# From y to the heads' scores: tile by tile instead of drained stages, with scores from h4, masks on ScalarE, and row sums inverted by node

**Trace summary.** How to read it: one execution, slowest core, us unless ns; L and a number is a source line. 1 busy time by engine, 2 the same in 40 slices (tenths; PEclk the granted TensorE clock), 3 DMA queues, 4 the chain that set the end, 5 groups by cost and what they waited for, 6 DMA issues and landing times.

```text
span 1893.1 us, 13329 instructions
## 1 busy us (share of the span) xinstructions
PE 1364.6 (72%) x3769; PEld 642.3 (34%) x3769; DVE 1504.5 (79%) x2038; ACT 1033.7 (55%) x1661; POOL 663.8 (35%) x489
## 2 busy tenths in 40 slices
PE   4999999879997408988999650885640009887886
PEld 2444445434443204543444320442220004343343
DVE  5445666379999999717899999996679979999963
ACT  3201225379998998137999899802310006565541
POOL 0000000046665564004566546430000009787740
PEclk9999999989998758999999875898775559998899
DMA  7502321100112000000111200001341110110101
GB/s 272 214 1 72 132 86 61 62 0 1 46 61 75 0 1 1 1 31 16 46 33 44 99 7 0 1 0 61 125 179 44 44 61 30 40 49 30 63 0 59
DMA packets 27983, 101.61 MB, mean 54 GB/s; under 512 B 3051, under 2 KB 3947, under 8 KB 27917
## 3 DMA queue, kind: packets, MB, share of 16 engines
q1 hardware_dynamic: 27916, 100.84, 15.1%
HBM read 95.04 MB, written 5.79 MB: 53 GB/s over the span
## 4 chain that ended last, share of the span: by engine, by line
DVE 50%; PE 32%; POOL 7%; issue 6%; ACT 4%; DMA 1%; DVEq 0%; ACTq 0%; SPq 0%; POOLq 0%
DVE ps L940 13%; DVE arena L940 12%; POOL arena L409 7%; DVE arena L1086 6%; PE ps L1180 6%; PE ps L1347 5%; PE ps L1253 4%; PE ps L1205 4%; PE ps L1275 3%; DVE ps L1005 2%; PE ps L1223 2%; PE ps L1314 2%; DVE arena L1146 1%; DVE arena L1120 1%; PE ps L1427 1%
## 5 line engine op out<-in xcount | busy, mean ns | idle before, releaser
L1180 PE MATMUL ps<-arena 128*128 128x512 f32 x726 | 320.4, 597 | 10.1 <-issue 3.2
L396 POOL TENSOR_SCALAR arena<-arena 128x1 f32<-128x1 f32 x192 | 184.9, 963 | 274.1 <-ACT arena L524 272.8
L524 ACT ACTIVATE arena<-arena 128x1354 bf16<-128x1354 f32 x192 | 273.5, 1424 | 9.3 <-POOL arena L390 3.3
L940 DVE SCALAR_TENSOR_TENSOR ps<-arena 128x1354 f32<-128x1354 f32 x168 | 274.0, 1631 | 0.5
L940 DVE SCALAR_TENSOR_TENSOR arena<-arena 128x1354 bf16<-128x1354 f32 x168 | 272.7, 1623 | 0.5
L532 ACT ACTIVATE arena<-arena 128x1354 bf16<-128x1354 f32 x192 | 270.8, 1410 | 0.0
L1427 PE MATMUL ps<-arena 128*128 128x512 f32 x528 | 223.9, 585 | 56.4 <-ACT arena L693 38.9
L409 POOL TENSOR_TENSOR arena<-arena 128x1354 f32<-128x1354 f32 x72 | 221.4, 3108 | 46.9 <-DVE arena L1146 46.9
L397 POOL TENSOR_SCALAR arena<-arena 128x1 f32<-128x1 f32 x192 | 229.1, 1193 | 18.6
L1347 PE MATMUL ps<-arena 128*128 128x512 f32 x484 | 224.6, 613 | 8.8 <-ACT arena L568 5.7
L1180 PEld LDWEIGHTS ps<-arena 128*128 128x128 f32 x726 | 138.4, 192 | 184.2 <-issue 176.3
(11 more groups left out here) (174 smaller groups left out, 1905.4 us busy)
## 6 DMA issues: line engine op xcount, KB each, us to landing
arena<-adjT_blocks SPq DMA_DIRECT2D x44, 704.0 KB, 4.0
arena<-score_rows SPq DMA_DIRECT2D x24, 677.0 KB, 4.3
arena<-adj_rows SPq DMA_DIRECT2D x22, 704.0 KB, 4.7
arena<-adjT_rows SPq DMA_DIRECT2D x22, 704.0 KB, 6.2
arena<-L_gnn_U SPq DMA_DIRECT2D x4, 1024.0 KB, 8.9
arena<-x SPq DMA_DIRECT2D x1, 2816.0 KB, 11.2
x_spill<-arena SPq DMA_DIRECT2D x1, 2816.0 KB, 9.1
arena<-x_spill SPq DMA_DIRECT2D x1, 2816.0 KB, 14.0
```

The costliest lines, as they stand in the source:

```text
L396: step(e.tensor_scalar(ge[:, c], signs[:, c], float(N), mid[:, c], ALU.add, ALU.mult))
L524: e.activation(ACT_SCRATCH[0], E[:, t, :], ACT.Sign, bias=mid[:, t:t + 1], accum_out=signs[:, t:t + 1]).then_inc(S["act_sum"], 1)
L940: e.scalar_tensor_tensor(out=OWN_SCRATCH[passes[0] % 2], in0=E[:, t, :], scalar=mid[:, t:t + 1], in1=E[:, t, :], op0=ALU.is_gt, op1=ALU.mu ...
L1180: last = e.matmul(acc, lhs[:, k, :], rhs[:, k, :], start=(k == 0), stop=(k == NT - 1 and not last_open))
```

**Timings so far.**

| What | Value |
| --- | --- |
| median of 3 runs | 1892.16 us (1892.05 to 1895.22) |
| the profiled execution: time, span | 1894.88 us, 1893.1 us |
| VectorE busy | 1504.5 us (79%) |
| TensorE busy | 1364.6 us (72%) |
| ScalarE busy | 1033.7 us (55%) |
| GpSimd busy | 663.8 us (35%) |
| mean granted TensorE clock | 0.875 |

**Reference program.**

```python
# L2: A = softmax over the kept logits; two steps; N = 1354 nodes, D = 512
Y = X + Z                                   # Z sums both steps' products
y = (Y - mean(Y)) * rsqrt(var(Y) + 1e-5) * gamma + beta
x = x + y
# L3: 8 heads of 64
h = maximum(layernorm(x), 0)
Wh = einsum('nf,hfd->hnd', h, W)
e_src = einsum('hnd,hd->hn', Wh, a1)
e_dst = einsum('hnd,hd->hn', Wh, a2)
e = leaky_relu(e_src[:, :, None] + e_dst[:, None, :], 0.2)
e = where(adj > 0, e, -9e15)
att = softmax(e, axis=-1)
out = elu(einsum('hnm,hmd->hnd', att, Wh))
# concatenated heads then pass a four-layer MLP; x = x + MLP
```

**Change tried.** The drained stages 7, 8 and 9 go. The layer norm of Y, y, x and its layer norm are made for groups of tiles (0 to 3, 4 to 6, 7 and 8, 9, 10); the first groups stand between VectorE's selections (`FINISH_Y`). GpSimd adds beta to x in the stage that makes h3 instead of during the last selections. TensorE folds a1 and a2 into W once (`project_scores`), so a tile's 16 scores come from h4 by a narrow product; the full projection Wh runs behind the scores. ScalarE makes both masks with Sign and Identity, the first during the selections, the second during the maxima. In the heads' stage, the sums of the first three pairs go to HBM, come back as 128 x 22 values by node, are inverted, go out again and are broadcast into `inv`; the last pair keeps the wide reciprocal. `dmax` is unrolled, and has 10 scratch rows, one of them in PSUM.

```diff
...
+            e.wait_ge(S["p4_product"], NT)
...
+            for t in range(NT):
+                two_back(e, S["mask_sign"], t)
+                e.dma_start(mask_raw[t % 2], ins["adj_rows"][t * P:(t + 1) * P, :]).then_inc(S[f"row{t % 2}_in"], 16)
+            e.wait_ge(S["pt_turned"], 2 * NT)
+
+            def load_mask_t(t):
+                if t >= 2:
+                    e.wait_ge(S["mask_sign"], NT + t - 1)
+                e.dma_start(PT[t % 2], ins["adjT_rows"][t * P:(t + 1) * P, :]).then_inc(S[f"row{t % 2}_in"], 16)
+            load_mask_t(0)
+            load_mask_t(1)
...
+            def inverse_rows(pair):
+                mine = rows_dram[2 * pair:2 * pair + 2, :]
+                e.wait_ge(S["pads_ready"], 5)
+                e.wait_ge(S["head_kept"], 12 * (pair + 1))
+                for u in range(2):
+                    e.dma_start(mine[u:u + 1, :], QKT[u * HD:u * HD + 1, :]).then_inc(S["sums_out"], 16)
+                e.wait_ge(S["sums_out"], 48 * pair + 32)
+                e.dma_start(by_node, mine.rearrange("u (p k) -> p u k", k=NT)).then_inc(S["sums_in"], 16)
+                e.wait_ge(S["inverses"], pair + 1)
+                e.dma_start(mine.rearrange("u (p k) -> p u k", k=NT), by_node).then_inc(S["sums_out"], 16)
+                e.wait_ge(S["sums_out"], 48 * (pair + 1))
+                if pair:
+                    e.wait_ge(S["enc_ready"], pair)
+                for u in range(2):
+                    e.dma_start(inv[u * HD:(u + 1) * HD, :], mine[u:u + 1, 0:N].to_broadcast([HD, N])).then_inc(S["inv_in"], 16)
...
+            e.wait_ge(S["beta_in"], 16)
+            for t in range(NT):
+                e.wait_ge(S["h3_ready"], t + 1)
+                e.tensor_tensor(out=F[0][:, t, :], in0=F[0][:, t, :], in1=beta_b, op=ALU.add).then_inc(S["x_beta"], 1)
...
+            def mask_signs(t):
+                e.wait_ge(S[f"row{t % 2}_in"], ROWS_AGAIN[t % 2] + 16 * (t // 2 + 1))
+                e.wait_ge(S["keep_ready"], NT + (704 * (t + 1) - 1) // N + 1)
+                e.activation(mneg[:, t, :], mask_raw[t % 2], ACT.Sign).then_inc(S["mask_sign"], 1)
+
+            def mask_far(t):
+                e.wait_ge(S["mask_sign"], t + 1)
+                e.activation(mneg[:, t, :], mneg[:, t, :], ACT.Identity, scale=-FAR, bias=far).then_inc(S["mask_done"], 1)
+
...
+            def masks(first, last):
+                mask_signs(first)
+                for t in range(first + 1, last):
+                    mask_signs(t)
+                    mask_far(t - 1)
+                mask_far(last - 1)
+
+            def h4(group, first, last):
+                e.wait_ge(S["ln_affine"], group + 2)
+                for t in range(first, last):
+                    e.activation(F[1][:, t, :], F[0][:, t, :], ACT.Relu, scale=col(lna, t), bias=col(lnb, t)).then_inc(S["h4_ready"], 1)
+
+            def keep_h4(t):
                 e.wait_ge(S["h4_turned"], t + 1)
-                two_back(e, S["wh_done"], t)
-                e.activation(HT[b], bank(2 + b), ACT.Copy).then_inc(S["h4_copied"], 1)
-                if not isinstance(t, int) or t < NT - 1:
-                    h4(t + 1, 1 - b)
+                e.activation(F[1][:, t, :], bank(t % 2), ACT.Copy).then_inc(S["h4_copied"], 1)
+
...
+            masks(0, 4)
+            turned(1, 6)
+            root_of(4, 0)
+            masks(4, 7)
+            turned(1, 7)
+            masks(7, 10)
+            turned(1, 8)
+            root_of(4, 0)
+            root_of(3, 4)
+            masks(10, NT)
+            turned(1, 9)
+            h4(0, 0, 4)
+            for t in LATE_TURNS:
+                keep_h4(t)
+            keep_scores(0, 4)
+            turned(1, 10)
+            root_of(3, 4)
+            root_of(2, 7)
+            h4(1, 4, 7)
+            root_of(2, 7)
+            root_of(1, 9)
+            h4(2, 7, 9)
+            keep_h4(4)
+            keep_h4(5)
+            keep_h4(6)
+            root_of(1, 9)
+            keep_h4(7)
+            root_of(1, 10)
+            h4(3, 9, 10)
+            keep_h4(8)
+            root_of(1, 10)
+            keep_h4(9)
+            keep_scores(4, 10)
+            h4(4, 10, NT)
+            keep_h4(10)
+            keep_scores(10, NT)
             e.wait_ge(S["ed_turned"], 1)
-            e.activation(QKT[0:8, :], ps[0:8, 4 * 512:4 * 512 + NP], ACT.Copy).then_inc(S["ed_row"], 1)
-            e.wait_ge(S["ed_row"], 1)
-            end_stage(e, 9)
+            e.activation(QKT[0:8, :], ps[0:8, 1536:1536 + NP], ACT.Copy).then_inc(S["ed_row"], 1)
+            mask_t_signs(0)
+            for t in range(1, NT):
+                mask_t_signs(t)
+                keep_wh(t - 1)
+                mask_t_far(t - 1)
...
+            def variances(first, last):
+                for t in range(first, last):
+                    mark(e.bn_aggr(out=mean_var[:, t, :], in_=stats[:, t, :]))
+                e.wait_ge(S["link"], chain[0])
+                ts(rad[:, first:last], mean_var[:, first:last, 1], 0.25, 0.25 * EPS, ALU.mult, ALU.add).then_inc(S["sqrt_in"], 1)
+
+            def inverse_deviations(first, last):
+                r, q, dst = root[:, first:last], rad[:, first:last], lna[:, first:last]
+                roots[0] += 1
+                e.wait_ge(S["sqrt_out"], roots[0])
+                link(e.reciprocal(dst, r))
+                link(e.tensor_tensor(out=dst, in0=dst, in1=q, op=ALU.mult))
+                link(e.tensor_tensor(out=dst, in0=dst, in1=r, op=ALU.add))
+                link(e.reciprocal(dst, dst))
+
+            def y_begin(first, last):
+                e.wait_ge(S["ln_stats"], NT + last)
+                variances(first, last)
+
+            def y_end(first, last):
+                inverse_deviations(first, last)
+                e.wait_ge(S["gam_in"], 16)
+                for t in range(first, last):
+                    mark(e.scalar_tensor_tensor(out=F[0][:, t, :], in0=F[0][:, t, :], scalar=mean_var[:, t, 0:1], in1=gamma_b,
+                                                op0=ALU.subtract, op1=ALU.mult))
+                e.wait_ge(S["link"], chain[0])
+                e.wait_ge(S["x_back"], 16)
+                for t in range(first, last):
+                    e.scalar_tensor_tensor(out=F[0][:, t, :], in0=F[0][:, t, :], scalar=col(lna, t), in1=F[1][:, t, :],
+                                           op0=ALU.mult, op1=ALU.add).then_inc(S["x3_ready"], 1)
+
+            def x3_begin(first, last):
+                e.wait_ge(S["x3_ready"], last)
+                for t in range(first, last):
+                    mark(e.bn_stats(out=stats[:, t, :], in_=F[0][:, t, :]))
+                e.wait_ge(S["link"], chain[0])
+                variances(first, last)
+
+            def x3_end(first, last):
+                inverse_deviations(first, last)
+                e.scalar_tensor_tensor(out=lnb[:, first:last], in0=mean_var[:, first:last, 0], scalar=-1.0, in1=lna[:, first:last],
+                                       op0=ALU.mult, op1=ALU.mult).then_inc(S["ln_affine"], 1)
...
+            def at_6():
+                y_begin(0, 4)
+
+            def at_7():
+                y_end(0, 4)
+
+            def at_8():
+                x3_begin(0, 4)
+                y_begin(4, 7)
+
+            def at_9():
+                x3_end(0, 4)
+                y_end(4, 7)
+
+            FINISH_Y = {6: at_6, 7: at_7, 8: at_8, 9: at_9}
...
+                for t in OWN_ROWS:
+                    select_rows(s, (t,))
+                    if s and t in FINISH_Y:
+                        FINISH_Y[t]()
                 end_lead(s, 1)
...
+                for t in LEAD_ROWS[s][1]:
+                    select_rows(s, (t,))
+                    if s and t in FINISH_Y:
+                        FINISH_Y[t]()
+            x3_begin(4, 7)
+            y_begin(7, 9)
+            x3_end(4, 7)
+            y_end(7, 9)
+            x3_begin(7, 9)
+            add_attention(9)
+            y_begin(9, 10)
+            x3_end(7, 9)
+            y_end(9, 10)
+            x3_begin(9, 10)
+            add_attention(10)
+            y_begin(10, NT)
+            x3_end(9, 10)
+            y_end(10, NT)
+            x3_begin(10, NT)
+            x3_end(10, NT)
...
             def invert(pair):
+                e.wait_ge(S["sums_in"], 16 * (pair + 1))
+                e.reciprocal(by_node, by_node).then_inc(S["inverses"], 1)
+
+            def divide(pair):
+
+                e.wait_ge(S["inv_in"], 32 * (pair + 1))
+                e.tensor_tensor(out=heads2, in0=heads2, in1=inv, op=ALU.mult).then_inc(S["ev_b"], 1)
+                clip(pair)
...
-            FINISH = {(0, 6): invert, (0, 9): divide, (1, 0): elu}
+            FINISH = {(0, 5): invert, (0, 9): divide, (1, 0): elu}
             for h in range(HEADS):
                 head(h)
-            for finish_pair in (invert, divide, elu):
+            for finish_pair in (divide_last, elu):
...
+            def project_scores():
+                e.wait_ge(S["wcat_in"], 48)
```

(145 more changed lines are left out.)

100 lines of the change are left out of this document (39 added, 61 removed).

**Effect.** Faster: a run takes 4.5% less time than it did.

The changed kernel takes 1808.45 us, the median of four runs (1805.43 to 1810.09), against 1893.69 us before in the same comparison: a ratio of 0.9548, interval 0.953 to 0.9566, so 85.2 us less. The profiled execution of after took 1805.43 us, the fastest of its four, so differences between the two traces come out some 4 us larger than the medians' difference.

What follows compares the result with a forecast made beforehand. The prediction took a serial path of 121.7 us, from the last selection to the first head's maxima, as the bound. Saving 66 us there and 15 us in the heads' stage gave 1892 - 66 - 15 = 1811 us, range 1795 to 1835.

Steps and rivals of the forecast that it cites:

- the stretch ahead of the heads' maxima: From the last selection to the first head's maxima: 121.7 us becomes roughly 14 + 41.5 = 55.5, about 66 us saved.
- the heads' row sums: Heads' stage: row sums inverted by node, removing the 8.61 us reciprocal for three pairs; 5 us saved per pair, 15 in all.
- The tail behind the last selection: VectorE work and the row's transfer left between the last selection and the first maxima: 41.5 us.
- VectorE's passes beside the last attention product: Behind the last selection: VectorE passes for tiles 4 to 9, which hide the last attention product, about 22 us.
- the last tile's y: Behind the last selection: VectorE passes for tile 10, 7 us.
- its turn, scores and row copy: Behind the last selection, after tile 10's passes: that tile's turn, scores and the row copy, 6 us.
- the row's way through HBM: Ahead of the maxima: from the row's store to the first maximum, the same 6.5 us as before.
- The growth of the selections: Groups of y moved between VectorE's selections: an estimated 19 us added, less some 5 us, roughly 14.
- relief from GpSimd: In the selections: some 5 us less because GpSimd's eleven beta additions no longer run beside them.
- the row sums' way through HBM: Heads' stage: row sums cross HBM twice, and VectorE waits some 6 us for the first crossing at slot 5.
- GpSimd's stalls in a pair: Heads' stage: a 69.0 us pair has 18 GpSimd additions at 2.99 us needing 53.8; 15.2 us are stalls.
- The feared way to the other side: ScalarE's order and early scores regrow the tail, VectorE waits out four row transfers per pair: about 1905 us; slower, chance 0.03.

**Why the prediction was right, and where it was off.**

The forecast was 1811 us, in a range of 1795 to 1835; measured were 1808.45 us. Of the 81 us that it expected to save, 66 were to come from the stretch ahead of the heads' maxima and 15 from the heads' row sums; 85.2 us were saved.

**The main cause.** Between the last selection and the heads' maxima the old kernel ran a serial stage: TensorE turned a tile of h4, waited for ScalarE's copy, and multiplied it by the full 512-column weight, and only the result gave the scores. In the chain of waits before the change a tile takes 4.98 us (start us, us, what):

```profile
1351.83 3.70 PE ps L1275 x8
1356.81 3.70 PE ps L1275 x8
1361.79 3.70 PE ps L1275 x8
```

With scores taken straight from h4 by 16 columns, that product moved beside the row copy and the maxima, which VectorE fills anyway: the maxima took 135.4 us before and 135.2 us after, with 35.9 us of TensorE work now under them. With the wide product alone put back ahead of the last score the kernel took 1845.89 us, 37.4 us more, the largest part of the 85.2 us that putting back a single part shows. With turns, copies, scores and wide products tile by tile behind the last h4, and y behind the selections, it took 1856.93 us, 48.5 us more. In that run TensorE is busy for 57.1 of the stage's 58.5 us; in the old trace it waited 8.9 us for the copies. What these waits cost by themselves no run shows.

**The sum over that stretch held: 66 us forecast, 71.2 us in the trace** (121.7 to 40.3 us behind the last selection, less 10.2 us by which the selections grew). The tail behind the last selection was forecast at 41.5 us and took 40.3 us, and part of that closeness is luck, as its parts miss in both directions. VectorE's passes beside the last attention product were forecast at 22 us and took 16.8; the last tile's y took 9.3 us instead of 7; its turn, scores and row copy took 7.6 us instead of 6; the row's way through HBM took the 6.5 us forecast.

The growth of the selections missed too: 10.2 us instead of 14, which was 19 us of added passes less 5 us of relief from GpSimd. The relief was larger, 7.0 us, the difference between the two traces over the passes of nine selections, and the added passes were smaller, 10.2 + 7.0 = 17.2 us. With GpSimd's additions alone put back beside the selections the kernel took 1813.46 us, 5.0 us more; in that trace the same passes cost 4.8 us more, as the additions meet fewer of them than before, so 5.0 us doesn't contradict 7.0 us.

**Making y between the selections was worth little by itself.** VectorE was busy for 104.8 of 106.8 us there before, so a pass that moves in lengthens the stage by its own time. With all of y, and the early scores that need it, put back behind the last selection the kernel took 1816.58 us, 8.1 us more.

**The inverses saved more than was forecast: 15 us forecast, 19.1 us in the trace, 20.3 us in the run that puts the wide reciprocals back** (1828.78 us). The mechanism was as forecast, the size was off. The forecast let VectorE wait about 6 us for the row sums' way through HBM, a figure that no run shows, and counted 5 us saved per pair. It also took GpSimd's stalls in a pair as 15.2 us, from additions at 2.99 us; by the trace the 18 additions took 55.7 us (3.13 us each) and the stalls were 13.3 us before and 7.0 us after. The chain of waits after the change, one pair (start us, us, what):

```profile
1551.95 1.29 DMA score_rows<-arena
1553.26 1.70 DMA arena<-score_rows
1554.98 0.30 DVE arena L1261
1555.30 2.21 DMA score_rows<-arena
...
1558.03 5.14 DMA arena<-score_rows
1563.19 2.13 DVE arena L1266
...
1579.39 29.92 POOL arena L449 x10
...
1642.10 29.93 POOL arena L449 x10
```

The sums go out and come back in 1.29 and 1.70 us, so VectorE waited 2.6 us, not 6, and GpSimd, whose additions pace this stage, found work in time: its wait at this place was 7.3 us behind the 8.6 us reciprocal, and now there are two, of 0.6 and 0.3 us. A pair takes 1642.10 - 1579.39 = 62.7 us against 69.0 us. The way back, 2.21 and 5.14 us, is nearly covered by VectorE's other slots; it delayed the division by 0.4 us at most. The Trainium skill, page "VectorE: DVE Perf Modes", section "First, the fixed hardware budget", says that the reciprocal is an iterative divide with a repeat count of 8. The trace agrees in kind: 8.61 us for 1354 columns where a plain pass over as many took 1.6 us, so 5.3 times as long, and 0.3 us for 22.

**The feared way to the other side did not come.** It was that ScalarE's fixed order and TensorE's early score tiles hold up the selections. They take 117.0 us of which VectorE is busy for 114.1, and VectorE waited at most 2.7 us at the row sums' first crossing and 0.4 us at their last in each pair. The danger showed in another order: with y behind the selections, VectorE was busy for only 23 of the last 40 us before the row copy.

**What isn't told apart.** The stage put back tile by tile together with y (48.5 us), the reciprocals (20.3 us) and the beta additions (5.0 us) make 73.8 of 85.2 us, if they add up; y and the stage did not, so this is a rough account. The remaining 11.4 us weren't isolated. The traces suggest where they are: from the end of the last selection to the last h4 or, in the old kernel, the first, the old kernel took 1337.1 - 1287.1 = 50.0 us against 42.4 us in the run with y and the stage put back, and its stage from there to the row copy took 1400.8 - 1337.1 = 63.7 us against 58.5. Those 12.8 us lie in y by normalise, scale and add in turns between ScalarE and VectorE, and in VectorE's products, sums and masks; which of them wasn't tried. VectorE was busy for 45.6 of the old stage's 63.7 us, so had only the projection left, its products, sums and masks would still have stood on the path: that the masks went to ScalarE and the sums into the folded weights is likely a condition of the gain, argued here and not run. The barriers alone are small at the two that VectorE passes in y, where its next instruction came 0.2 us after its last one.

**What to carry to other kernels.**

Look for a large product on the serial path whose consumer needs only a narrow projection of it: fold the two weights, take the narrow result first, and run the large product beside the next stage that another engine fills. Work moved into a stage that its engine already fills comes back at full length (VectorE's selections grew by 10.2 us here), so such a move pays only by what it then covers. A slow elementwise operation on repeated rows is cheap on the compact form, even by way of HBM, if other work covers the crossing.

**What the runs showed of the hardware.**

VectorE's passes with two SBUF operands lengthen while GpSimd adds two SBUF tiles: means of 2987 and 1622 ns became 3197 and 1863 ns in the old kernel, and 3093 and 1745 ns with only those additions put back; the pass that reads one operand from PSUM stayed at 1628 ns in all three. The Trainium skill, page "SBUF — State Buffer", section "SBUF: two separate sides", says that VectorE with two SBUF inputs and a GpSimd operation that reads SBUF take a shared port pair by an exclusive lock, and that the loser blocks. By that rule, of the passes here those with two SBUF operands slow down and the one with an operand in PSUM doesn't, and the traces agree.

The granted clock showed in the narrow scores. With y behind the selections it was 1.00 (2.4 GHz) until the last attention product ended at 1296.5 us; TensorE then waited 0.9 us for its next turn and 1.2 us for its next score, and from 1301.7 us on, up to the row copy, the clock was 0.50 (1.2 GHz) and a tile's score took 1.7 to 1.9 us. In the changed kernel the last attention product ended at 1312.4 us, and the clock was still 1.00 from 1320.0 to 1322.1 us, with scores at 0.96 to 1.07 us. TensorE had waited 1.6 us for a copy by then; from 1323.4 us on, up to the row copy, the clock was 0.50, and the last tile's score took 1.73 us. The wide products at lower clocks beside the maxima (0.64 in that window) cost no time that the trace shows: the maxima took 135.2 us with them and 135.4 us without.
